# A macaron block on one core: the second block's x turned by DMAs and VectorE, and another order of the first units

## The chip, the cores and the metric

The kernel runs on one core of a Trainium2 chip. The metric is the device time of one execution in microseconds (us), and the median of several runs is compared.

The engines are TensorE (PE in the rows; its weight loads, LDWEIGHTS, are PEld), VectorE (DVE), ScalarE (ACT), GpSimd (POOL) and SyncE (SP), whose queue issues all DMAs here. Each engine works through its own instructions in order, and semaphores join them.

## The reference

```python
# x: (8, 256, 512) f32; w_gate, w_up: (1376, 512) and w_down: (512, 1376), ternary times one scale
def ffn(x):
    xf = x / 128
    inter = silu(xf @ w_gate.T) * (xf @ w_up.T)
    inter_q = trunc(clip(inter * 128, -128, 127)).astype(int8)
    return trunc(clip((inter_q @ w_down.T) * 128, -128, 127)).astype(int8)

x = x + 0.5 * ffn(layernorm(x))
x = x + attn(layernorm(x))      # attn(x) = x + softmax(q q^T / sqrt(256)) q, 8x8 at each of 512 positions
x = x + 0.5 * ffn(layernorm(x))
```

The attention works for each of the 512 last-axis positions on its own: 8 batch rows, 256 channels.

## The kernel before

The 2048 rows of x are 16 tiles of 128 tokens; four tiles make a block (512 tokens, NB = 4 blocks). Each of the two feed-forward halves (f = 0 before attention, f = 1 after) walks over the four blocks. `first` marks block 0 of f = 0, `last` the fourth block of either half.

**One block.** VectorE norms the four tiles: `ln_stats` and `ln_aggregate` (L926, L933), the root on GpSimd (`rstd`, L1382 and L1385), then `ln_apply` (L948) into `xn`. x must then be turned, so that its 512 features lie on partitions. ScalarE makes the high part (`t_xhi`, f32) and VectorE the low rest (`t_xlo`, f16). TensorE then works through IT = 11 *units* of 128 of the 1376 inner features. A unit is four *sweeps* of four matmuls over 512 columns: gate and up, each with the high part and the low part (L499; the low part uses a half-precision copy of the weights, `w_half`, made by GpSimd, L1400). A unit goes on through ScalarE's silu (L720), VectorE's product `intermediate` (L1025), ScalarE's sign (L727), VectorE's `double` (L1016) and two ScalarE copies (`keep_ints`, L733 and L742), which give the int8 product `q`. The down product (L516, 44 matmuls) needs q of all 11 units.

**Turning x.** There are two ways. In f = 0 TensorE turns it: `turn_x` (L428), 16 transposes between a block's last unit and its down product. In f = 1 (`flips`) SyncE sends 16 DMAs of 64 KB from `xn` to a buffer `x_quarters` (`move_x`, L351) once the norm is done. VectorE then turns the 32x32 squares with four `flip` instructions (L979). ScalarE and VectorE make the two parts from that (`keep_flipped_x`, L711, and `keep_flipped_rest`, L986). The flips stand in VectorE's program ahead of `intermediate` in units 7 to 10, and the first of them waits for all 16 DMAs.

**The start.** SyncE issues four x tiles and then the weights step by step: step i is 128 rows of gate and up and, two steps late, 128 columns of down. Every weight tile is turned on TensorE (L404) and copied by ScalarE (`keep_weight`, L694): 33 in all, and the down product of block 0 waits for the 33rd. TensorE begins with 13 matmuls without use (`keep_clock`, L584), turns step 0's weights and the four x tiles, and begins unit 0. The weights are turned two steps ahead of the units. GpSimd halves the weights in order. Between steps 1 and 2 it waits for `down_max`, which VectorE makes after the last low part of x (L1350), and reduces it over partitions (L1418). The half-precision copies of step 2 stand behind that on GpSimd.

After block 0's loads SyncE loads all weights again (`load_again`), for a check that blocks 1 to 3 of f = 0 carry out on ScalarE and VectorE (L811, L1054).

## Time and profile before

| | us |
|---|---|
| median of 3 runs | 485.2 (483.12 to 486.16) |
| the profiled execution's own time | 483.8 |
| its span, first to last instruction | 481.7 |
| TensorE busy | 465.0 |
| VectorE, ScalarE, GpSimd busy | 321.4, 346.1, 69.7 |

The profile shows one execution. Its own time is 2.1 us above the span, and 1.4 us below the median. Busy times are sums over the span; what a part of the kernel is worth is read from the part itself.

### The profile page before, as it was taken

To read this page: it belongs to the slowest core of one execution; us is meant where nothing else is said; L and a number is where in the kernel's file an instruction comes from. 1 tells how busy PE (TensorE), PEld (TensorE's weight loads), DVE (VectorE), ACT (ScalarE), POOL (GpSimd) and SP (SyncE) were. 2 spreads that over 40 slices of the span, in tenths; PEclk is the share of its full clock that TensorE was granted. 3 is DMA by queue.
4 is the path that set the end of the run, shared out by engine and by line. 5 is a ranking of instruction groups with operands and counts; after the bars stand their busy time and mean duration, and the time that the engine had idled before them with its cause. 6 is when DMAs were issued, how large, how long until landed. Compare 5 with 4: busy or idle time off the path is not lost.

```text
span 481.7 us, 7687 instructions
## 1 busy us (share of the span) xinstructions
PE 465.0 (97%) x2386; PEld 295.1 (61%) x2394; DVE 321.4 (67%) x678; ACT 346.1 (72%) x652; POOL 69.7 (14%) x136
## 2 busy tenths in 40 slices
PE   7999999999999999999899899999999999999994
PEld 4666655665665655654899666646655666555652
DVE  6456657778687857668798975477657664763334
ACT  3798777788688878796466546586668766876674
POOL 4332710500041001121121101000200020000000
PEclk9999999999999999999999999999999999999999
DMA  8992340322032300000000001202120202020002
GB/s 290 357 325 83 84 152 24 83 70 62 3 85 65 82 0 1 1 1 1 1 0 2 1 1 38 50 0 88 27 63 0 87 18 70 0 87 1 1 1 93
DMA packets 29381, 28.89 MB, mean 60 GB/s; under 512 B 3232, under 2 KB 19872, under 8 KB 29344
## 3 DMA queue, kind: packets, MB, share of 16 engines
q1 hardware_dynamic: 29344, 28.45, 19.4%
q8 instruction: 17, 0.28, 0.2%
q14 instruction: 20, 0.16, 0.1%
HBM read 21.10 MB, written 4.19 MB: 53 GB/s over the span
## 4 chain that ended last, share of the span: by engine, by line
PE 81%; DVE 6%; ACT 6%; issue 3%; SPq 2%; POOL 1%; DMA 0%; ACTq 0%; DVEq 0%; POOLq 0%
PE bank L499 58%; PE bank L516 11%; PE bank L590 3%; PE bank L638 2%; SPq L351 2%; PE bank L428 2%; PE bank L404 1%; DVE doubled L1016 1%; PE bank L584 1%; PE bank L615 1%; PE bank L628 1%; ACT inter L752 1%; ACT ints L733 1%; ACT signs L727 1%; ACT signs L754 1%
## 5 line engine op out<-in xcount | busy, mean ns | idle before, releaser
L1016 DVE SCALAR_TENSOR_TENSOR doubled<-signs,inter 128x512 int16<-128x512 int8 (+1 forms) x116 | 80.7, 696 | 62.6 <-ACT signs L727 41.0
L1025 DVE SCALAR_TENSOR_TENSOR inter<-bank,up_scale,inter 128x512 f32<-128x512 f32 (+1 forms) x86 | 64.1, 746 | 65.3 <-PE bank L499 57.7
L499 PE MATMUL bank<-t_xhi,t_wgate 128*128 128x512 f32 (+1 forms) x348 | 103.4, 418 | 0.9 <-ACT t_xhi L703 0.9
L720 ACT ACTIVATE inter<-bank,silu_scale 128x512 f32<-128x512 f32 (+1 forms) x88 | 60.5, 687 | 58.7 <-PE bank L499 55.7
L499 PE MATMUL bank<-t_xhi,t_wup 128*128 128x512 f32 (+1 forms) x348 | 98.1, 403 | 0.0
L499 PE MATMUL bank<-t_xlo,t_hgate 128*128 128x512 f16 (+1 forms) x348 | 89.7, 380 | 0.1
L499 PE MATMUL bank<-t_xlo,t_hup 128*128 128x512 f16 (+1 forms) x348 | 89.4, 379 | 0.0
L733 ACT ACTIVATE ints<-doubled 128x512 int8<-128x512 int16 (+1 forms) x116 | 72.7, 627 | 10.5 <-DVE doubled L1016 10.4
L499 PEld LDWEIGHTS bank<-t_xhi,t_wgate 128*128 128x128 f32 (+1 forms) x348 | 63.9, 186 | 18.3 <-ACT t_xhi L703 1.1
L499 PEld LDWEIGHTS bank<-t_xhi,t_wup 128*128 128x128 f32 (+1 forms) x348 | 64.5, 186 | 16.7
L727 ACT ACTIVATE signs<-inter 128x512 int8<-128x512 f32 (+1 forms) x86 | 53.3, 620 | 19.9 <-DVE inter L1025 19.6
L499 PEld LDWEIGHTS bank<-t_xlo,t_hup 128*128 128x128 f16 (+1 forms) x348 | 34.2, 100 | 40.5 <-issue 1.4
L516 PE MATMUL bank<-t_wdown,stage 128*128 128x512 bf16 (+1 forms) x258 | 56.9, 379 | 1.0 <-ACT stage L742 0.6
L499 PEld LDWEIGHTS bank<-t_xlo,t_hgate 128*128 128x128 f16 (+1 forms) x348 | 31.3, 100 | 41.8 <-issue 11.2
L742 ACT ACTIVATE stage<-ints 128x512 bf16<-128x512 int8 (+1 forms) x86 | 54.2, 630 | 2.7
L516 PEld LDWEIGHTS bank<-t_wdown,stage 128*128 128x128 bf16 (+1 forms) x264 | 25.4, 98 | 31.7 <-ACT stage L742 1.4
L1382 POOL TENSOR_TENSOR ln_ve<-ln_mv,eps 128x1 f32<-128x1 f32 (+1 forms) x21 | 7.9, 377 | 167.9 <-DVE ln_mv L933 160.2
L752 ACT ACTIVATE inter<-bank,down_scale 128x512 f32<-128x512 f32 x30 | 20.3, 676 | 5.8 <-PE bank L516 5.8
L1054 DVE SCALAR_TENSOR_TENSOR t_sign<-t_sign,scale_col,stage 128x512 int8<-128x512 int8 x33 | 24.2, 734 | 0.0
L1046 DVE SCALAR_TENSOR_TENSOR x_res<-ints,x_res 128x512 int8 (+1 forms) x30 | 20.7, 689 | 4.2 <-ACT ints L733 4.0
L926 DVE BATCH_NORM_STATS2 ln_st<-x_res 128x6 f32 (+1 forms) x28 | 18.6, 681 | 3.7 <-DMA x_res<-in_L_attn_x_dram 3.6
L811 ACT ACTIVATE t_sign<-stage 128x512 int8<-128x512 bf16 x33 | 20.3, 614 | 0.0
(105 smaller groups left out, 483.1 us busy)
## 6 DMA issues: line engine op xcount, KB each, us to landing
stage<-in_L_ffn_w_gate_dram SPq DMA_DIRECT2D x20, 256.0 KB, 6.0
stage<-in_L_ffn_w_up_dram SPq DMA_DIRECT2D x20, 256.0 KB, 4.1
stage<-in_L_ffn_w_down_dram SPq DMA_DIRECT2D x20, 256.0 KB, 4.5
out_dram<-x_res SPq DMA_DIRECT2D x15, 256.0 KB, 2.0
x_res<-in_L_attn_x_dram SPq DMA_DIRECT2D x3, 1024.0 KB, 9.3
stage<-xn SPq DMA_DIRECT2D x48, 64.0 KB, 2.0
x_res<-in_L_attn_x_dram SPq DMA_DIRECT2D x4, 256.0 KB, 3.4
stage<-in_L_ffn_w_gate_dram SPq DMA_DIRECT2D x2, 192.0 KB, 6.1
```

What stands on the lines that cost most here:

```text
L499: last = nc.tensor.matmul(to[0:isz[i], 0, :], w[:, k, P * i:P * i + isz[i]], m.xt[part][:, k, :], start=(opens and k == 0), stop=(closes a ...
L516: product = nc.tensor.matmul(bank[DOWN_BANK + st][:, 0, :], m.q[0:isz[i], i, P * st:P * st + P], m.wd[0:isz[i], i, :], start=(i == 0), sto ...
L720: nc.scalar.activation(inter[0:n, i % 2, :], bank[GATE_BANK + i % 2][0:n, 0, :], ACT.Silu, scale=silu_scale[0:n, i:i + 1] if m.ternary els ...
L727: nc.scalar.activation(signs[0:isz[i], i % 2, :], inter[0:isz[i], i % 2, :], ACT.Sign).then_inc(s.sign_done, 1)
L733: nc.scalar.activation(ints[0:n, p, :], doubled[0:n, p, :], ACT.Copy, scale=0.499).then_inc(s.int_ready, 1)
L742: nc.scalar.activation(m.q[0:isz[i], i, :], ints[0:isz[i], i % 2, :], ACT.Copy).then_inc(s.q_ready, 1)
L752: nc.scalar.activation(inter[:, p, :], y, ACT.Identity, scale=down_scale[:, 0:1] if m.ternary else 2 * ACT_SCALE)
L811: nc.scalar.activation(m.sign[:, i % 2, :], stage_upper[:, CHECK0 + i, :], ACT.Sign).then_inc(s.sign_ready, 1)
L1016: nc.vector.scalar_tensor_tensor(doubled[0:n, p, :], signs[0:n, p, :], -0.5, inter[0:n, p, :], ALU.mult, ALU.add).then_inc(s.doubled, 1)
L1025: nc.vector.scalar_tensor_tensor(inter[0:n, i % 2, :], bank[UP_BANK + i % 2][0:n, 0, :], up_scale[0:n, i:i + 1] if m.ternary else 2.0, int ...
L1046: nc.vector.scalar_tensor_tensor(x_res[:, tile, :], ints[:, p:p + 1, :], 0.5, x_res[:, tile, :], ALU.mult, ALU.add).then_inc(s.block_done, 1)
L1054: nc.vector.scalar_tensor_tensor(sign, sign, scale_col[:, bass.ds(slot, 1)], stage[:, CHECK0 + i, :], ALU.mult, ALU.not_equal, accum_out=v ...
```

## The change

- Block 1's x (the second block of f = 0) is turned as in f = 1: `flips` now holds for `first` too. SyncE gets a `move_x` ahead of its second loading of the weights, and `turn_x` at the end of block 0 goes away. VectorE's four flips stand around `intermediate` in units 8 and 9, two in each. The norm for block 1 begins at unit 2 instead of 3 and takes two tiles a unit.
- In f = 1 the next block's norm begins ahead of unit 0, with all four statistics at once, and the flips stand one unit or half a unit earlier.
- ScalarE loads silu's table as its first work.
- At the start only two x tiles are loaded ahead of step 0's weights. Units 0 and 1 are written out by hand (`first_units`): their sweeps are halved into 256 columns, the first for tiles 0 and 1 and the second for tiles 2 and 3, and the turning of tiles 2 and 3 stands between them. x of block 1 is loaded after step 2 instead of step 5.
- GpSimd's order of roots and halved weights follows that.

The core of the diff:

```diff
-            for st in range(ST):
+            for st in range(2):
                 sp.dma_start(x_res[:, st, :], x_tiles[:, st, :]).then_inc(tile_landed[st], 16)
             for i in range(IT):
+                if i == 1:
+                    for st in range(2, ST):
+                        sp.dma_start(x_res[:, st, :], x_tiles[:, st, :]).then_inc(tile_landed[st], 16)
                 n = isz[i]
                 for w, slot in ((w_gate, gate_slot + i), (w_up, up_slot + i)):
                     sp.dma_start(stage[0:n, slot, :], w[P * i:P * i + n, :]).then_inc(gate_up_landed[i], 16)
                 if i >= DOWN_LAG:
                     load_down(i - DOWN_LAG)
-                if i == IT // 2:
+                if i == 2:
                     load_x(1)
...
-            def move_x(blk):
+            def move_x(f, blk):
                 sp.wait_ge(s.ln_done, ST * (blk + 1))
...
             if m.ternary:
+                sp.wait_ge(s.turned_weight, place[CHECK0 + IT - 1] + 1)
+                sp.wait_ge(s.scales_ready, 2 * (CHECK0 + IT - up_slot))
+                move_x(0, 1)
                 for kind in range(3):
                     for i in range(IT):
+                        if kind == 0 and i == IT - ST:
+                            sp.wait_ge(s.x_flipped, ST)
                         load_again(kind, i)
...
-                at_least(pe, s.weight_ready, n - 3)
-                if m.ternary and n in (2, 3):
-                    pe.wait_ge(s.x_lo, n - 1)
+                if m.ternary and n < 6:
+                    at_least(pe, s.weight_ready, n - 1)
+                elif m.ternary and n < 8:
+                    pe.wait_ge(s.x_lo, n - 3)
+                else:
+                    at_least(pe, s.weight_ready, n - 3)
...
+            def turn_tile_at_start(st):
+
+                pe.wait_ge(s.ln_done, st + 1)
+                at_least(pe, s.x_lo, st - 1)
+                to = turn_bank(m, 0, st)
+                for k in range(KC):
+                    last = nc.tensor.transpose(to[:, k, :], xn[:, st, k::KC], ident[:, :])
+                last.then_inc(s.turned_x, 1)
+
+            def half_sweep(which, i, part, c, opens, closes):
+
+                w = m.w_half[which] if part else m.w[which]
+                cols = slice(c * 512 // 2, (c + 1) * 512 // 2)
+                to = bank[(UP_BANK if which else GATE_BANK) + i]
+                for k in range(KC):
+                    last = nc.tensor.matmul(to[:, 0, cols], w[:, k, P * i:P * i + P], m.xt[part][:, k, cols],
+                                            start=(opens and k == 0), stop=(closes and k == KC - 1))
+                if closes:
+                    last.then_inc(s.up_ready if which else s.gate_ready, 1)
+
+            def first_units():
+
+                turn_tile_at_start(0)
+                turn_weights(0)
+                turn_tile_at_start(1)
+                pe.wait_ge(s.x_hi, 2)
+                half_sweep(0, 0, 0, 0, True, False)
+                turn_weights(1)
+                pe.wait_ge(s.weight_ready, 2)
+                half_sweep(1, 0, 0, 0, True, False)
+                pe.wait_ge(s.weight_ready, 3)
+                half_sweep(0, 1, 0, 0, True, False)
+                pe.wait_ge(s.weight_ready, 4)
+                half_sweep(1, 1, 0, 0, True, False)
+                turn_tile_at_start(2)
+                pe.wait_ge(s.x_lo, 2)
+                for which in range(2):
+                    pe.wait_ge(s.half_ready, which + 1)
+                    half_sweep(which, 0, 1, 0, False, False)
+                turn_tile_at_start(3)
+                for which in range(2):
+                    pe.wait_ge(s.half_ready, which + 3)
+                    half_sweep(which, 1, 1, 0, False, False)
+                turn_weights(2)
+                pe.wait_ge(s.x_hi, ST)
+                half_sweep(0, 0, 0, 1, False, False)
+                half_sweep(1, 0, 0, 1, False, False)
+                pe.wait_ge(s.x_lo, ST)
+                half_sweep(0, 0, 1, 1, False, True)
+                half_sweep(1, 0, 1, 1, False, True)
+                turn_weights(3)
+                for which in range(2):
+                    half_sweep(which, 1, 0, 1, False, False)
+                    half_sweep(which, 1, 1, 1, False, True)
...
-                done = 1 if f and isinstance(j, int) and j == 0 else 0
+                done = 1 if f and isinstance(j, int) and j == 0 else 2 if first and m.ternary else 0
                 for i in range(done, IT):
-                    if first and m.ternary and i:
+                    if first and m.ternary:
                         turn_weights(i + 2)
                     gate_up(blk, i, first)
...
-                    if not flips(m, f):
+                    if not flips(m, f, first):
                         turn_x(blk + 1)
                     down(f, blk, first)
...
             if m.ternary:
-                keep_weights(0)
-                for st in range(ST):
-                    keep_x(0, st)
+                act.wait_ge(constants, 1)
+                load_table(ACT.Silu)
+                keep_x(0, 0)
+                keep_weight(gate_slot)
+                keep_x(0, 1)
+                keep_weight(up_slot)
                 keep_weights(1)
+                keep_x(0, 2)
+                keep_x(0, 3)
             else:
...
+            def stats_of_next(f, j):
+
+                for st in range(ST):
+                    ln_stats(NB * f + j + 1, st, bass.ds(ST * (j + 1) + st, 1))
+                ln_stats_made(f, NB * f + j + 1, ST - 1)
...
-                stats_at, apply_at = (3, 8) if first else (0, 6)
+                stats_at, apply_at = (2, 7) if first else (0, 6)
                 for i in range(IT - 1 if last else IT):
                     if first and m.ternary and i + 1 < IT:
                         scales(i + 1)
                     if first and i == stats_at:
                         dve.wait_ge(x_landed[1], 16 * m.loads)
-                    if flips(m, f) and not last:
-                        if i in (1, 2):
-                            ln_stats_made(f, blk + 1, 2 * i - 1)
-                        elif i >= IT - ST:
-                            flip(f, j, i - IT + ST)
-                    if not flips(m, f) and not last and stats_at < i <= stats_at + ST:
+                    if flips(m, f, first) and not last:
+                        if first and i - stats_at in (1, 2):
+                            ln_stats_made(f, blk + 1, 2 * (i - stats_at) - 1)
+                        elif not first and i == 0:
+                            stats_of_next(f, j)
+                        elif i in (IT - 3, IT - 2):
+                            flip(f, j, 2 * (i - IT + 3) + (0 if first else 1))
+                    if not flips(m, f, first) and not last and stats_at < i <= stats_at + ST:
                         ln_stats_made(f, blk + 1, i - stats_at - 1)
                     if f == 0 and not first and 2 <= i < 2 + ST:
...
-                        two_tiles_ahead(f, j, i)
-                    if not flips(m, f) and not last and i == IT - 2:
+                    if flips(m, f, first) and first and 0 <= i - stats_at < 4:
+                        two_tiles_ahead(f, j, i - stats_at)
+                    if flips(m, f, first) and first and i in (IT - 3, IT - 2):
+                        flip(f, j, 2 * (i - IT + 3) + 1)
+                    if flips(m, f, first) and not first and not last:
+                        if i == 0:
+                            for st in range(ST):
+                                ln_aggregate(st)
+                        elif i < 3:
+                            two_tiles_ahead(f, j, i + 1)
+                        elif i in (IT - 4, IT - 3):
+                            flip(f, j, 2 * (i - IT + 4))
...
+                stats_at_start(0)
+                stats_at_start(1)
+                apply_at_start(0)
+                apply_at_start(1)
+                stats_at_start(2)
+                stats_at_start(3)
+                keep_x_rest(0, 0)
+                apply_at_start(2)
+                keep_x_rest(0, 1)
+                apply_at_start(3)
+                keep_x_rest(0, 2)
+                keep_x_rest(0, 3)
...
-            rstd_ln(0)
+            rstd_ln(0, [0])
             if m.ternary:
-                halve_weights(range(2))
+                halve_weight(0, 0)
+            rstd_ln(0, [1, 2])
+            if m.ternary:
+                halve_weight(0, 1)
+                halve_weights([1])
                 pool.wait_ge(s.down_max, 1)
                 nc.gpsimd.partition_all_reduce(down_max[:, 1:2], down_max[:, 0:1], P, RMAX).then_inc(s.max_of_all, 1)
-                halve_weights(range(2, 9))
-            rstd_ln(1)
+                halve_weights(range(2, 6))
+                rstd_ln(1, [0])
+                halve_weights([6])
+                rstd_ln(1, [1, 2])
+                halve_weights(range(7, IT))
+            else:
+                rstd_ln(1)
             if m.ternary:
-                halve_weights(range(9, IT))
                 pool_mask(pool)
+                pool.wait_ge(s.x_flipped, ST)
                 pool.wait_ge(s.turned_weight, place[CHECK0 + IT - 1] + 1)
                 pool.wait_ge(s.scales_ready, 2 * IT)
                 clear_last_check_slot()
```

## Rows read from the trace of the kernel before

**Rows 1.** The page: TensorE's share (part 1), chain by engine (part 4).

```profile
PE 465.0 (97%) x2386; PEld 295.1 (61%) x2394; DVE 321.4 (67%) x678; ACT 346.1 (72%) x652; POOL 69.7 (14%) x136
...
PE 81%; DVE 6%; ACT 6%; issue 3%; SPq 2%; POOL 1%; DMA 0%; ACTq 0%; DVEq 0%; POOLq 0%
```

**Rows 2.** Timeline of all engines from the start: start, us, engine, line, operation [idle <-releaser].

```profile
7.79 0.86 PE L404 MATMUL bank<-ident_bf,stage 128*128 128x128 bf16 x8
...
8.48 2.15 PE L428 MATMUL bank<-ident,xn 128*128 128x128 f32 x16
...
9.41 2.07 ACT L703 ACTIVATE t_xhi<-bank 128x512 fp32r<-128x512 f32 x4
...
10.05 2.48 DVE L971 SCALAR_TENSOR_TENSOR t_xlo<-bank,t_xhi 128x512 f16<-128x512 f32 x4 [0.79 <-ACT t_xhi L703]
...
11.54 1.20 PE L499 MATMUL bank<-t_xhi,t_wgate 128*128 128x512 f32 x4 [0.91 <-ACT t_xhi L703]
...
13.09 0.21 DVE L1350 TENSOR_REDUCE down_max<-stage 128x1 f32<-128x64 f32 x1
...
14.30 0.61 POOL L1400 CAST t_hup<-t_wup 128x512 f16<-128x512 f32 x1
...
20.95 0.38 POOL L1418 PARTITION_ALL_REDUCE down_max<-down_max  x1 [6.04 <-issue]
20.99 0.88 PE L404 MATMUL bank<-ident_bf,stage 128*128 128x128 bf16 x12
...
22.70 1.04 PE L499 MATMUL bank<-t_xlo,t_hgate 128*128 128x512 f16 x4
```

**Rows 3.** The same view where attention ends: a sweep over 256 columns, and the next.

```profile
277.90 0.74 PE L437 MATMUL bank<-t_xhi,t_wgate 128*128 128x256 f32 x4 [0.21 <-ACT t_xhi L703]
...
278.48 1.10 PE L449 MATMUL bank<-t_xhi,t_wup 128*128 128x512 f32 x4
```

**Rows 4.** The same view of the first block, from its sixth unit to its end.

```profile
40.90 1.07 DVE L1016 SCALAR_TENSOR_TENSOR doubled<-signs,inter 128x512 int16<-128x512 int8 x1
...
51.97 0.75 DVE L1025 SCALAR_TENSOR_TENSOR inter<-bank,up_scale,inter 128x512 f32<-128x512 f32 x1 [1.47 <-PE bank L499]
...
57.43 0.57 ACT L694 ACTIVATE t_wdown<-bank 96x512 bf16<-96x512 bf16 x1
...
59.74 2.07 PE L428 MATMUL bank<-ident,xn 128*128 128x128 f32 x16
...
61.87 9.46 PE L516 MATMUL bank<-t_wdown,stage 128*128 128x512 bf16 x43
```

**Rows 5.** The same view of the second half's first two blocks: norm, moves, flips, down.

```profile
294.29 1.00 DVE L948 TENSOR_SCALAR xn<-x_res,ln_mv,ln_rs 128x512 f32<-128x512 f32 x2
...
295.31 11.41 SPq L351 DMA_DIRECT2D stage<-xn  x16
...
308.20 1.10 DVE L979 STREAM_TRANSPOSE xn<-stage 128x512 f32<-128x512 f32 x1 [2.99 <-DMA stage<-xn]
...
317.26 4.27 PE L516 MATMUL bank<-t_wdown,stage 128*128 128x512 bf16 x19
...
322.14 5.36 PE L516 MATMUL bank<-t_wdown,stage 96*128 96x512 bf16 x24 [0.60 <-ACT stage L742]
...
345.11 10.28 SPq L351 DMA_DIRECT2D stage<-xn  x16
...
356.86 1.10 DVE L979 STREAM_TRANSPOSE xn<-stage 128x512 f32<-128x512 f32 x1 [1.85 <-DMA stage<-xn]
...
359.96 1.10 DVE L979 STREAM_TRANSPOSE xn<-stage 128x512 f32<-128x512 f32 x1
```

**Rows 6.** Stretches (start:end), TensorE's busy time first, granted clock as PEclk.

```profile
234.00:236.00 2.00, 0.63 (x6) 0.63 (x7) 1.96 (x7) 0.89 (x2) 0.00 (x0) 1.00 0.00 0
...
474.00:475.00 1.00, 0.61 (x6) 0.30 (x4) 0.61 (x1) 1.00 (x4) 0.00 (x0) 1.00 0.20 72
...
479.00:480.00 1.00, 0.00 (x0) 0.00 (x0) 0.00 (x0) 0.00 (x0) 0.00 (x0) 0.65 0.47 148
```

More of the change, by code:

```diff
@@ L219, in quarters, with turn_bank @@
             return bank[i][:, 0, :].rearrange("p (g k) -> p g k", k=P)
+        def turn_bank(m, blk, st):
+            at_start = m.ternary and isinstance(blk, int) and blk == 0
+            return quarters(TURN_BANKS[st % 2 if at_start else st])
         def prep_bank(m, n):
-            b = bank[PREP_BANK + n % 4][:, 0, :]
+            b = bank[PREP_BANK + (n % 2 if m.ternary and n < 4 else n % 4)][:, 0, :]
             return (b.bitcast(BF16)[:, 0:512] if m.ternary else b).rearrange("p (g k) -> p g k", k=P)
@@ L265, in at_least, with flips, turned_blocks, moved_blocks @@
                 eng.wait_ge(semaphore, value)
-        def flips(m, f):
-            return m.ternary and f == 1
+        def flips(m, f, first):
+            return m.ternary and (f == 1 or first)
+        def turned_blocks(m, blk):
+            return blk - 1 if m.ternary and not (isinstance(blk, int) and blk == 0) else blk
+        def moved_blocks(f, j):
+            return j + 1 + f
         def part_of(st):
@@ L366, in sync_program @@
                 if m.ternary:
-                    move_x(NB + j + 1)
+                    move_x(1, NB + j + 1)
                 store(j)
@@ L476, in gate_up @@
                     sweeps = [(gate, hi), (up, hi)]
-                elif first and i < 2:
-                    sweeps = [(gate, hi), (up, hi), (gate, lo), (up, lo)]
                 elif first:
@@ L503, in gate_up @@
                         last.then_inc(s.up_ready if which else s.gate_ready, 1)
-                    if first and m.ternary and i == 0 and part == hi:
-                        turn_weights(2 if which else 1)
             def down(f, blk, first):
@@ L519, in part @@
                     return product
-                if flips(m, f):
+                if flips(m, f, first):
                     for st in range(2):
-                        pe.wait_ge(s.down_copied, ST * (blk - 1) + st + 1)
+                        at_least(pe, s.down_copied, ST * (blk - 1) + st + 1)
                         part(st, range(IT - 1))
@@ L655, in tensor_program @@
                 keep_clock(13)
-                turn_weights(0)
-                turn_x(0)
+                first_units()
             else:
@@ L842, in ffn_block @@
                         return
-                    if flips(m, f) and i == IT - 1:
+                    if flips(m, f, first) and i == IT - 1:
                         keep_flipped_x(f, j, 0)
@@ L853, in ffn_block @@
                         sign_of_slot(j, i)
-                if not flips(m, f):
+                if not flips(m, f, first):
                     keep_x(blk + 1, 0)
@@ L943, in ln_apply @@
                 dve.wait_ge(s.ln_rstd, len(PARTS) * blk + (part or part_of(st)))
-                if m.ternary and not isinstance(blk, int) or m.ternary and blk >= NB:
+                if m.ternary:
                     at_least(dve, s.x_lo, ST * blk)
@@ L1075, in ffn_block @@
                     intermediate(blk, i)
-                    if not flips(m, f) and not last and stats_at < i <= stats_at + ST:
+                    if not flips(m, f, first) and not last and stats_at < i <= stats_at + ST:
                         ln_aggregate(i - stats_at - 1)
@@ L1081, in ffn_block @@
                         check_slot(j, i - 1)
-                    if not flips(m, f) and not last:
+                    if not flips(m, f, first) and not last:
                         if stats_at <= i < stats_at + ST:
@@ L1100, in ffn_block @@
                     double_inter(blk, i)
-                    if flips(m, f) and not last and i < 4:
-                        two_tiles_ahead(f, j, i)
-                    if not flips(m, f) and not last and i == IT - 2:
+                    if flips(m, f, first) and first and 0 <= i - stats_at < 4:
[10 more added lines that the diff above has]
+                            flip(f, j, 2 * (i - IT + 4))
+                    if not flips(m, f, first) and not last and i == IT - 2:
                         for st in range(IT - 1 - apply_at, ST):
@@ L1115, in ffn_block @@
                     for st in range(ST):
-                        if flips(m, f):
+                        if flips(m, f, first):
                             keep_flipped_rest(blk + 1, st)
@@ L1376, in pool_program, with rstd @@
             s = m.s
-            def rstd(aggregated, eps_added, ready, ve, mv, rs, j):
-                for n, (lo, hi) in enumerate(PARTS):
+            def rstd(aggregated, eps_added, ready, ve, mv, rs, j, parts=range(len(PARTS))):
+                for n in parts:
+                    lo, hi = PARTS[n]
                     pool.wait_ge(aggregated, ST * j + hi)
```

59 lines of the change are left out of this document (32 added, 27 removed).

## The prediction

> **What bounds the kernel now.** I read the page first. TensorE is busy 97% of the span, and 81% of the chain that ended last lies on it [rows 1]. So a microsecond counts only if TensorE stands still or has work taken away. VectorE, ScalarE and the DMAs count where they make it wait. Then I followed the timeline at the three places that the change touches.
>
> *The start* [rows 2]. TensorE turns step 0's weights at 7.79, turns four x tiles in 2.15 us, waits 0.91 for the high parts, begins unit 0 at 11.54 and reaches the turning of step 4's weights at 20.99. From 11.54 on it is dense. On GpSimd the reduction over partitions begins at 20.95 after 6.04 us in which the engine waited for nothing that the profile shows. It had come free at 14.91 (14.30 and 0.61), long after `down_max` was made at 13.09 + 0.21 = 13.30. Unit 2's low gate sweep, which needs the half-precision weights queued behind that reduction, begins at 22.70.
>
> *The end of block 0* [rows 4]. `turn_x` holds TensorE from 59.74, the down product from 61.87 for 9.46 us, so block 1 begins at 71.33.
>
> *The flips of f = 1* [rows 5]. In its first block the norm ends at 295.29 (294.29 and 1.00) and SyncE issues 16 DMAs in 11.41 us. The first flip begins at 308.20, 12.9 us after the norm. One block later it is 11.75 us (345.11 to 356.86). From there a flip, a product, ScalarE's sign and a doubling take 3.10 us a unit (356.86 to 359.96). In the first block the flips come late for TensorE: it waits 0.60 us before 322.14 for the last q.
>
> **Part 1, the first two units.** TensorE is free at 7.79 as before, since the 13 matmuls without use stay. It turns tile 0 (2.15 / 4 = 0.54 us), step 0's weights (8.48 - 7.79 = 0.69) and tile 1: 9.56. ScalarE's copy of tile 1's high part takes 2.07 / 4 = 0.52, so the first half sweep starts at about 10.1 instead of 11.54: 1.4 us earlier. But two tiles are still to be turned (2 x 0.54 = 1.07). Halving the sweeps isn't free either: four matmuls over 256 columns took 0.58 us from start to start (277.90 to 278.48) [rows 3], where a whole sweep takes (5.36 / 24) x 4 = 0.89 by the pitch of the down product [rows 5]. For the eight high sweeps in halves that is at most 16 x 0.58 - 8 x 0.89 = 2.2 us for all 16 halves, and nothing at the low end. I take 0.5, near the low end, since the pair measured had a wait just ahead of it. So 10.1 + 9.45 + 1.07 + 0.5 = 21.1 against 20.99: **nothing gained** (from -0.4 to +1.8).
>
> The table load of silu goes off ScalarE's way at the start. TensorE doesn't wait for silu there, so it counts nothing; if it did, the load would be one ScalarE instruction.
>
> Step 2's half-precision weights come later, however. `down_max` stands on VectorE behind the last low part of x, which now needs tile 3. TensorE turns that after four high half sweeps, step 1's weights, tile 2 and two low half sweeps: 10.1 + 4 x 0.53 + 0.55 + 0.54 + 0.9 + 0.54 = 14.75. ScalarE's part is 0.6 and VectorE's 2.48 / 4 = 0.62 [rows 2], which gives 16.0. `down_max` followed the last low part by 13.30 - 12.53 = 0.8 us before, so it is ready at 16.8 instead of 13.30. GpSimd is free by then and waits for it. If the 6.04 us begin only then, the reduction ends at 16.8 + 6.04 + 0.38 = 23.2 and the first copy 0.6 later, at 23.8. TensorE wants it at 21.1 + 0.7 + 0.95 = 22.75. Unit 2's low sweep thus starts at 23.8 instead of 22.70: **+1.1 us**. If the 6.04 us run while GpSimd waits, this is 0; if TensorE starts slower, the two overlap and don't add. I keep 0 to +2.
>
> x of block 1 comes sooner on the queue (after step 2). SyncE's issues and the loads ran ahead of TensorE by several steps; I count nothing, and up to +1 if step 3 lands late.
>
> **Part 2, block 0's end.** Removed: `turn_x`, 61.87 - 59.74 = **-2.1 us** of TensorE. Added: 16 DMAs on SyncE, four flips on VectorE (1.10 each), and ScalarE and VectorE read `xn` instead of a bank at about the same price.
>
> When does the moved x land? The second pair of tiles is normed after the doubling of unit 5. That began at 40.90 before, with statistics ahead of it that are now elsewhere, and took 1.07 beside GpSimd's work; I take 41.2 for its end. Two tiles take 1.00 [rows 5], so the norm ends at 42.2, and with the 1.1 us of part 1 at 43.3. Adding 11.75 to 12.9 us, x has landed at M = 55.0 to 56.2. VectorE stands at the first flip, *ahead of* unit 8's product, for which the sweep was ready at 51.97 + 1.1 = 53.1. So the flip makes it wait for M, and all that follows in unit 8, 9 and 10 hangs on M:
>
> - flip 0 at M, flip 1 at M + 3.10;
> - then a flip (1.02), unit 10's scales (0.7) and flip 2 at M + 4.85, flip 3 at M + 7.95;
> - ScalarE signs unit 9 at M + 6.6 and only then copies the 33rd weight tile (0.57 [rows 4]): done at M + 7.8;
> - the last q comes as long after flip 3 as in f = 1 (flip 3 at 308.20 + 3 x 3.10 = 317.5, q at 322.14: 4.6 us), plus 0.5 for the weight copy in ScalarE's queue: M + 13.0;
> - after the last q, 24 matmuls of the down product are left, 5.36 us [rows 5]: block 1 begins at M + 18.4.
>
> TensorE has finished unit 10 at 59.74 + 1.1 = 60.8 and stands until M + 7.8 = 62.8 to 64.0 for the 33rd weight tile: 2.0 to 3.2 us. It then does 20 matmuls in 4.3 us and waits about 0.9 more for the last q. Block 1 begins at 73.4 to 74.6 instead of 71.33: +2.1 to +3.3, with part 1's 1.1 in it. I take +2.7. So the 2.1 us that `turn_x` gave up are more than spent, and the break-even is M = 52.9.
>
> SyncE's second load of the weights now waits behind `move_x` and, from its eighth DMA on, behind the flips. Its user is the check in block 1, more than 10 us later, so nothing. GpSimd's waits for the flips stand behind its last weight copies: nothing.
>
> **Part 3, f = 1.** The norm ends about 3.5 us (one unit) earlier in each of its three blocks, so the moves land before the first flip is due and the 0.60 us go. The four statistics (0.68 us each) stand ahead of unit 0's product, whose buffer TensorE wants back two units later: covered by some 1 us. But flips 2 and 3 now both fall between unit 8's doubling and unit 9's product. Laid out with the times above, the last q comes 4.4 us after unit 10, and the 20 matmuls that cover it take 4.3. So I take 0.15 us of waiting in each of three blocks: -0.6 + 0.45 = **-0.15**, from -0.6 to +1.5.
>
> **Sum.** +2.7 - 0.15 = +2.55. On the profiled execution's 483.8 that is 486.3. That execution lies 1.4 below the median of the runs shown, so I forecast **487.7** as a median, +0.5%. About 1% (4.9 us) is what a measurement of this kernel can tell from no change, so this is "no change".
>
> **The rivals.**
>
> *The moves land in time.* Were M below 52.9 - 2.2 = 50.7, VectorE would not wait. Block 0's end would then save the whole 2.1 us: +1.1 - 2.1 - 0.15 = -1.15, and if GpSimd's 6.04 us are hidden too, about -2.3: 482.9 to 484.1 as a median. For it speaks only that 64 KB is little to move. Against it: 16 issues in 10.28 us, three times alike in f = 1 [rows 5]. The Trainium skill, "DMA: Bandwidth & Descriptors", section "Issuing engines are not separate DMA queues", says that the sequencer's time to start a DMA is usually small relative to the DMA itself. By that rule this rival would hold; here the trace speaks against it, since the issues take 10 us and the flip begins about 1.5 us after the last of them. Chance 0.2.
>
> *The clock falls in the new wait.* TensorE would stand 2 to 3 us, and once more 0.9. In 234 to 236 it stood for 1.4 of 2 us and was granted the full clock. After its last work in 474 to 475, the clock was granted at 0.65 in 479 to 480, so it had fallen to the lower of its two levels (1.2 of 2.4 GHz) within that stretch [rows 6]. The new wait lies between the two cases. If the clock falls, the 20 matmuls that follow take up to 8.6 us instead of 4.3. 0.9 of that is covered by the wait for q, and part of the other 24 follow at the lower level, +1 to +3: +4.4 to +6.4 beyond the forecast's +2.55. As a median that is 492.1 to 494.1, **slower by 1.4 to 1.8%**. It decides if the stretch behind the wait has a granted clock under 1. The Trainium skill, "TensorE: Matmul & The Clock Gate", section "HAM oscillation", tells of matmul kernels that start again at half rate after a wait for DMAs. Chance 0.12.
>
> *The flips don't take the place of `turn_x`* (the wait of VectorE isn't on TensorE's way, because units 9 and 10 have slack): block 0 then ends near 71.3, even with before: 485.0 to 486. Chance 0.1, since the down product needs all 33 weight copies and q of every unit.
>
> **How the numbers follow.** Forecast 0.58 (485.5 to 490), in time 0.2, clock 0.12, slack 0.1. The range 482.0 to 491.5 takes in the first, nearly all of the second and the fourth, and leaves the clock's case out. Faster by over 1% (below 480.3) needs more than every saving together, 0.04. Slower by over 1% (above 490.1) is the clock's case, with a little of the forecast's upper end: 0.15. Within 1%: 0.81.
>
> **What the changed profile would show.** Right: unit 0 begins at about 10.1, step 4's weights near 21; GpSimd's reduction begins 6 us after a `down_max` at about 16.8, and unit 2's low gate sweep waits for it. No `turn_x` after block 0. The first flip idles until the moves have landed, at about 55 to 56; TensorE stands 2 to 3 us for ScalarE's weight copy before the down product, and block 1 begins at 73.4 to 74.6. In f = 1 no wait for moved x. Wrong: the first flip begins before unit 8's product is due, or TensorE goes from unit 10 into the down product without a gap, or the granted clock dips there.

## The result, and the profile after

The changed kernel took 488.5 us in the median (487.49 to 489.69, 6 runs), the kernel before 485.2 (483.12 to 486.16) beside it: ratio 1.0088, 95% interval 1.0068 to 1.0107, so slower: by 3.4 us between the medians, by 0.9% in the ratio of the runs. Forecast were 487.7, a range of 482.0 to 491.5, and a difference too small to be told from no change; the runs do tell it. The forecast's time holds, in part by luck: a cost that it put at the start didn't come, x landed later than it said, and the clock fell, which it had left out. These errors partly cancel.

The profiled execution took 489.69 us, the slowest of the six; its span is 487.9. The page, parts 1 and 4, beside [rows 1]:

```profile
PE 466.4 (96%) x2410; PEld 296.3 (61%) x2410; DVE 326.0 (67%) x682; ACT 344.6 (71%) x652; POOL 68.7 (14%) x136
...
PE 79%; DVE 8%; ACT 6%; issue 3%; SPq 2%; DMA 0%; POOL 0%; ACTq 0%; DVEq 0%; POOLq 0%
```

TensorE is busy about as long as before (466.4 against 465.0), but its share of the chain falls from 81% to 79% and VectorE's rises from 6% to 8%. That points to a new place where TensorE waits for VectorE.

The timeline of the start, beside [rows 2] (columns as there):

```profile
10.21 0.74 PE L471 MATMUL bank<-t_xhi,t_wgate 128*128 128x256 f32 x4 [0.69 <-ACT t_xhi L778]
...
16.93 0.21 DVE L1464 TENSOR_REDUCE down_max<-stage 128x1 f32<-128x64 f32 x1
...
20.96 0.87 PE L429 MATMUL bank<-ident_bf,stage 128*128 128x128 bf16 x12
...
21.64 1.18 PE L577 MATMUL bank<-t_xhi,t_wgate 128*128 128x512 f32 x4
...
21.86 0.38 POOL L1541 PARTITION_ALL_REDUCE down_max<-down_max  x1 [7.94 <-issue]
...
22.85 1.04 PE L577 MATMUL bank<-t_xlo,t_hgate 128*128 128x512 f16 x4
```

Unit 0 begins at 10.21, step 4's weights at 20.96 against 20.99: the halved sweeps gained nothing, as forecast. `down_max` is made at 17.14 (16.93 and 0.21; forecast 16.8). But the reduction begins 4.72 us after that (21.86 - 17.14), not 6.04, and unit 2's low gate sweep starts at 22.85 instead of 22.70: +0.15, not +1.1.

The timeline of block 0's second half and its end, beside [rows 4]:

```profile
32.49 0.24 DVE L1013 BATCH_NORM_AGGREGATE ln_mv<-ln_st 128x2 f32<-128x6 f32 x2
...
38.27 0.19 POOL L1497 TENSOR_TENSOR ln_ve<-ln_mv,eps 128x2 f32<-128x2 f32 x1 [8.65 <-issue]
...
39.31 1.57 DVE L1028 TENSOR_SCALAR xn<-x_res,ln_mv,ln_rs 128x512 f32<-128x512 f32 x2 [2.35 <-POOL ln_rs L1500]
...
43.92 1.58 DVE L1028 TENSOR_SCALAR xn<-x_res,ln_mv,ln_rs 128x512 f32<-128x512 f32 x2
...
45.60 11.01 SPq L368 DMA_DIRECT2D stage<-xn  x16
...
58.05 1.09 DVE L1059 STREAM_TRANSPOSE xn<-stage 128x512 f32<-128x512 f32 x1 [5.41 <-DMA stage<-xn]
...
59.82 1.16 PE L577 MATMUL bank<-t_xhi,t_wup 128*96 128x512 f32 x4 [1.21 <-DVE inter L1111]
...
65.03 0.57 ACT L769 ACTIVATE t_wdown<-bank 96x512 bf16<-96x512 bf16 x1
...
65.66 11.37 PE L592 MATMUL bank<-t_wdown,stage 128*128 128x512 bf16 x44 [3.81 <-ACT t_wdown L769]
...
76.68 1.29 PE L577 MATMUL bank<-t_xhi,t_wgate 128*128 128x512 f32 x4
```

Read it from the bottom up. The down product waited 3.81 us for ScalarE's 33rd weight copy (65.03), and took 11.37 instead of 9.46. The copy stands in ScalarE's queue behind unit 9's sign, which hangs on the first flip at 58.05. That flip stood 5.41 us for the moved x, and it stands ahead of unit 8's product (TensorE's 1.21 at 59.82 is the same wait). The moves began at 45.60, when the norm ended. And the norm was late: the statistics of the first two tiles were aggregated at 32.73, but GpSimd began their root only at 38.27, after 8.65 us in which it waited for nothing that the profile shows. VectorE waited 2.35 for it.

Block 1's first gate sweep begins at 76.68. Before, the same row stood at 70.98:

```profile
70.98 1.29 PE L499 MATMUL bank<-t_xhi,t_wgate 128*128 128x512 f32 x4
```

**Block 0 became 5.7 us longer.**

The granted clock (PEclk) in three stretches, columns as in [rows 6]:

```profile
66.00:67.00 1.00, 1.00 (x4) 0.30 (x2) 1.00 (x2) 0.97 (x3) 0.01 (x1) 0.50 0.83 279
68.00:69.00 1.00, 1.00 (x4) 0.37 (x3) 0.49 (x1) 0.92 (x2) 0.00 (x0) 0.50 0.79 234
70.00:72.00 2.00, 2.00 (x11) 0.93 (x10) 1.33 (x3) 1.56 (x3) 0.00 (x0) 1.00 1.01 377
```

Half from 66 to 69, 0.80 from 69 to 70, full again from 70, and 0.99 or more in each microsecond from 55 to 66, the wait included. So the clock fell to the lower level right behind the wait, 0.3 us after the down product had begun, and some 3.4 us of the product ran at it. In the second half, beside [rows 5]:

```profile
314.34 2.09 DVE L1059 STREAM_TRANSPOSE xn<-stage 128x512 f32<-128x512 f32 x2
...
322.73 9.77 PE L592 MATMUL bank<-t_wdown,stage 128*128 128x512 bf16 x44
...
332.15 1.29 PE L577 MATMUL bank<-t_xhi,t_wgate 128*128 128x512 f32 x4
```

and before:

```profile
327.15 1.29 PE L499 MATMUL bank<-t_xhi,t_wgate 128*128 128x512 f32 x4
```

The norm ends 17 us ahead of the first flip (at 297.73), the flips wait for no move, and TensorE goes into the down product without the 0.60 us. First block: 48.56 us (283.59 to 332.15) against 49.25 before (277.90 to 327.15): -0.69; each of the next two +0.09 (49.11 against 49.02). The last block, which prepares no next one, is as long as before. Net -0.5, forecast -0.15. The rest of the difference between the two spans, 1.0 us, lies behind the last instruction of VectorE, where the output's DMAs end.

### The profile page after: what moved, and what is told of

It reads as the page before. It is cut to its first block, busy times and chain, and to the rows that moved or that the text cites. A ratio compares the mean times of both kernels' runs of the same rounds, so it can differ in the third digit from the quotient of the medians.

```text
span 487.9 us, 7736 instructions
## 1 busy us (share of the span) xinstructions
PE 466.4 (96%) x2410; PEld 296.3 (61%) x2410; DVE 326.0 (67%) x682; ACT 344.6 (71%) x652; POOL 68.7 (14%) x136
## 4 chain that ended last, share of the span: by engine, by line
PE 79%; DVE 8%; ACT 6%; issue 3%; SPq 2%; DMA 0%; POOL 0%; ACTq 0%; DVEq 0%; POOLq 0%
PE bank L577 55%; PE bank L592 12%; PE bank L666 3%; PE bank L714 2%; SPq L368 2%; DVE doubled L1102 1%; PE bank L453 1%; PE bank L660 1%; PE bank L471 1%; PE bank L691 1%; DVE inter L1111 1%; PE bank L704 1%; ACT inter L827 1%; ACT signs L802 1%; ACT inter L795 1%
## 5 line engine op out<-in xcount | busy, mean ns | idle before, releaser
L1111 DVE SCALAR_TENSOR_TENSOR inter<-bank,up_scale,inter 128x512 f32<-128x512 f32 (+1 forms) x86 | 64.0, 745 | 56.9 <-PE bank L577 53.0
L577 PE MATMUL bank<-t_xhi,t_wgate 128*128 128x512 f32 (+1 forms) x340 | 101.1, 419 | 0.0
L577 PE MATMUL bank<-t_xhi,t_wup 128*128 128x512 f32 (+1 forms) x340 | 95.8, 403 | 1.2 <-DVE inter L1111 1.2
L577 PE MATMUL bank<-t_xlo,t_hgate 128*128 128x512 f16 (+1 forms) x340 | 87.7, 380 | 0.0
L577 PE MATMUL bank<-t_xlo,t_hup 128*128 128x512 f16 (+1 forms) x340 | 87.3, 379 | 0.0
L577 PEld LDWEIGHTS bank<-t_xhi,t_wup 128*128 128x128 f32 (+1 forms) x340 | 63.0, 185 | 18.0 <-DVE inter L1111 1.7
L577 PEld LDWEIGHTS bank<-t_xhi,t_wgate 128*128 128x128 f32 (+1 forms) x340 | 62.5, 186 | 17.1
L592 PE MATMUL bank<-t_wdown,stage 128*128 128x512 bf16 (+1 forms) x264 | 60.0, 387 | 3.8 <-ACT t_wdown L769 3.8
L1028 DVE TENSOR_SCALAR xn<-x_res,ln_mv,ln_rs 128x512 f32<-128x512 f32 (+1 forms) x32 | 17.8, 584 | 4.9 <-POOL ln_rs L1500 4.8
```

The costliest lines, as they stand in the source:

```text
L577: last = nc.tensor.matmul(to[0:isz[i], 0, :], w[:, k, P * i:P * i + isz[i]], m.xt[part][:, k, :], start=(opens and k == 0), stop=(closes a ...
L592: product = nc.tensor.matmul(bank[DOWN_BANK + st][:, 0, :], m.q[0:isz[i], i, P * st:P * st + P], m.wd[0:isz[i], i, :], start=(i == 0), sto ...
L1111: nc.vector.scalar_tensor_tensor(inter[0:n, i % 2, :], bank[UP_BANK + i % 2][0:n, 0, :], up_scale[0:n, i:i + 1] if m.ternary else 2.0, int ...
```

## The experiments

My theory after the result: x comes late because GpSimd's second idle stretch holds the norm, products queue behind the first flip's wait, and the clock falls behind TensorE's. The rivals: the flips' own work on VectorE, the new start, or the clock by itself. The 13 matmuls without use at the start take 4.53 to 5.71 us from run to run and shift all that follows. So block 1's start and the norm's end are given from the beginning of unit 2's first gate sweep (21.68 before, 21.64 after). Each group of runs had its own runs of the kernel before beside it (medians 484.1 to 485.2); the ratios are against these.

| kernel | median us | ratio to before (95%) | norm ends, from unit 2 | first flip | wait before down | block 1, from unit 2 |
|---|---|---|---|---|---|---|
| before | 485.2 | | | | 0 | 49.30 |
| after | 488.5 | 1.0068 to 1.0107 | 23.9 | 58.05 | 3.81 | 55.04 |
| after again | 488.2 | 1.0050 to 1.0101 | 22.3 | 56.94 | 4.04 | 54.04 |
| block 0 by TensorE | 484.0 | 0.9981 to 1.0012 | | | 0 | 50.79 |
| reduction late | 486.0 | 1.0007 to 1.0044 | 20.8 | 55.07 | 2.99 | 51.97 |
| matmuls in the wait | 487.5 | 1.0048 to 1.0100 | 22.2 | 56.33 | 0.82, 0.42 | 52.88 |
| flips behind products | 481.3 | 0.9925 to 0.9960 | 22.4 | 57.41 | 0 | 47.44 |
| the same, reduction late | 481.6 | 0.9922 to 0.9964 | 20.8 | 57.94 | 0, 0.42 | 47.72 |
| f = 1 alone | 484.0 | 0.9960 to 1.0001 | | | 0 | 49.04 |
| start and f = 1 | 483.0 | 0.9948 to 0.9987 | | | 0 | 49.33 |
| maximum early (one run) | 487.2 | | 22.3 | 56.47 | 4.22 | 53.85 |

**Block 0's x back to TensorE.** The edit, shortened:

```diff
-return m.ternary and (f == 1 or first)
+return m.ternary and f == 1          # and no move_x(0, 1), no waits for those flips
```

> Only the second block's x goes back to TensorE; the new start and the second layer's earlier norm stay. If the loss sits where block 0 waits for the moved x, block 1 begins within 0.5 us of the kernel before (71.3 to 71.8), the second layer gives back 0.4 to 0.5, and the time is 484.3 to 485.5 (ratio 0.998 to 1.001). If the new start (halves of 256 tokens, the maximum later, the reduction later) is what costs, 3 us or more stay: 487.5 to 488.5.

484.0, ratio 0.9996: the loss is gone. So it lay in block 0's turning, not in the start or f = 1. Block 0 is still 1.5 us longer than before (50.79 against 49.30). GpSimd's new order puts the last roots ahead of step 7's halved weights, and in this kernel they wait for statistics that come one tile a unit (until 43.83). TensorE's row for unit 7's low gate sweep ends that wait:

```profile
45.74 1.04 PE L574 MATMUL bank<-t_xlo,t_hgate 128*128 128x512 f16 x4 [1.12 <-POOL t_hgate L1510]
```

**The reduction behind the second block's root.** The edit, shortened:

```diff
-pool.wait_ge(s.down_max, 1); partition_all_reduce(...)     # ahead of step 2's halved weights
+                                                           # the same two lines behind step 8's
-if first and i == 5 and m.ternary:                         # VectorE's copies of its result
+if first and i == IT - 1 and m.ternary:
```

> GpSimd's reduction goes behind the second block's root and step 8's halves, and the copies that need it to VectorE's last step, so that no code load stands in the norm. If the second load made the norm late: norm ends 42.2 to 42.6 instead of 45.5, the moved x lands at 54.6 to 55.2 instead of 58.05, TensorE waits 1.5 to 2.2 instead of 3.8 ahead of the down products, block 1 begins 73.2 to 73.6 at the full clock (75 to 75.5 if the clock falls all the same), time 484.8 to 485.2 (486.5 to 487). If the flips' own 4.3 us on VectorE are the price, or the norm was late for another reason, the time stays at 488 to 489.

The timeline of this kernel:

```profile
32.61 0.24 DVE L1013 BATCH_NORM_AGGREGATE ln_mv<-ln_st 128x2 f32<-128x6 f32 x2
...
32.93 0.19 POOL L1497 TENSOR_TENSOR ln_ve<-ln_mv,eps 128x2 f32<-128x2 f32 x1 [3.20 <-DVE ln_mv L1013]
...
40.99 1.59 DVE L1028 TENSOR_SCALAR xn<-x_res,ln_mv,ln_rs 128x512 f32<-128x512 f32 x2
...
48.06 0.38 POOL L1546 PARTITION_ALL_REDUCE down_max<-down_max  x1 [5.76 <-issue]
...
55.07 1.11 DVE L1059 STREAM_TRANSPOSE xn<-stage 128x512 f32<-128x512 f32 x1 [4.34 <-DMA stage<-xn]
...
62.71 11.37 PE L592 MATMUL bank<-t_wdown,stage 128*128 128x512 bf16 x44 [2.99 <-ACT t_wdown L769]
...
73.73 1.28 PE L577 MATMUL bank<-t_xhi,t_wgate 128*128 128x512 f32 x4
```

With nothing of another kind ahead of it, the root begins 0.08 us after the aggregation ends (32.93 against 32.85) instead of 5.54. The norm ends at 42.58, the first flip starts at 55.07, TensorE waits 2.99 instead of 3.81, and the median is 2.5 us lower (486.0; the intervals don't overlap). The wait is longer than the 1.5 to 2.2 that I had expected, since TensorE reaches it earlier (at 59.7 instead of 61.9), and the clock still falls, to 0.50 from 63 to 66. The run also moves VectorE's copies of the reduction's result (0.8 us). They aren't what the norm gained: from the end of the first pair of tiles to the start of the second it is 3.1 us here (37.86 to 40.99) and in the second profile of the changed kernel (39.22 to 42.27). So the late root is shown as a part of the loss, but not all of it: 0.25% remains.

The idle stretch was to be seen before the change. The view by source line of the kernel *before*, for the root of block 1 (durations in ns, first and last start in us):

```profile
L1382 POOL TENSOR_TENSOR ln_ve<-ln_mv,eps x3: 186/188/189, 50.0 to 51.8; 128x1 f32<-128x1 f32 x2, 128x2 f32<-128x2 f32 x1
L1382 POOLq MODIFY_POOL_CONFIG  x2: 5/5/5, 42.5 to 42.5; - x2
...
  issue: 7.6, 1
```

POOLq is GpSimd's sequencer. Two configuration entries stand at 42.5, the same two that the changed kernel has at 13.9 ahead of its reduction, and the first addition follows at 50.0 after 7.6 us of "issue" idle. The reduction at 20.95 [rows 2] had cost one such stretch; the first addition behind it costs a second one. Before the change nobody was waiting for it.

**Matmuls without use in the wait.** The edit, shortened:

```diff
 if first:
+    pe.wait_ge(s.weight_ready, SLOTS - 1); keep_clock(14, at=bank 7)
     pe.wait_ge(s.weight_ready, SLOTS)
```

> 14 matmuls into an idle bank stand ahead of block 0's down products, so TensorE works through most of its 3.8 us wait; nothing is released by them. They add work that the reference doesn't need and change no value. If the half clock from 66 to 69 comes from that wait: granted clock 1.00 there, down products 9.5 to 10.0 instead of 11.4, 1.3 to 1.9 us less: 486.6 to 487.2. If the clock has another cause, or the last q (70.5) sets the end in either case: 488 to 489.

TensorE's timeline, then the clock:

```profile
59.97 3.19 PE L663 MATMUL bank<-ident_bf 128*128 128x512 bf16 x14
...
63.97 4.49 PE L595 MATMUL bank<-t_wdown,stage 128*128 128x512 bf16 x20 [0.82 <-ACT t_wdown L772]
...
68.89 5.36 PE L595 MATMUL bank<-t_wdown,stage 96*128 96x512 bf16 x24 [0.42 <-ACT stage L820]
...
73.90 1.29 PE L577 MATMUL bank<-t_xhi,t_wgate 128*128 128x512 f32 x4
```

```profile
66.00:67.00 1.00, 1.00 (x6) 0.41 (x5) 0.18 (x1) 1.00 (x3) 0.00 (x0) 1.00 1.04 401
68.00:69.00 1.00, 0.58 (x4) 0.11 (x2) 0.71 (x2) 0.97 (x3) 0.00 (x0) 1.00 1.05 406
```

The clock stays at 1.00, and the down product takes 4.49 and 5.36 around a wait of 0.42 for the last q. From the first flip to block 1 it is now 17.57 us (73.90 - 56.33); with the clock falling it was 18.63 in both profiles of the changed kernel. So the half clock costs 1.1 us here, because part of it lies where the last q would have been late anyway. The median is 1.0 lower, a little above what I had expected, and the two intervals overlap; the clock rows and the 17.57 carry this point.

**The flips behind the products.** The edit, shortened, partly in words:

```diff
-elif i in (IT - 3, IT - 2): flip(...)            # flip 0 ahead of unit 8's product, 1 to 3 around it and unit 9's
+if first and i == IT - 2: flip 0, flip 1         # after unit 9's double
+if first and i == IT - 1: flip 2 | double | flip 3
 # ScalarE: the last sign and q ahead of keep_flipped_x
```

> The four flips of block 0 stand behind steps 8 and 9's products on VectorE (two after step 9, two around step 10), and ScalarE takes the last sign and q ahead of x; the norm stays late and the moved x still lands at 58. If the price is that products queue behind the first flip's wait (5.4 us), TensorE doesn't wait for step 10's bank (1.2) nor for the last weights (3.8), the clock stays, and block 1 begins 69.5 to 71.5: time 481.5 to 483.5. If the lateness of x itself is the price (x is usable some 8 us after it lands, 66 to 67, and then the last products wait), block 1 begins 74 or later: 485.5 to 488.

The timeline of this kernel:

```profile
43.28 11.41 SPq L368 DMA_DIRECT2D stage<-xn  x16
...
57.41 2.09 DVE L1065 STREAM_TRANSPOSE xn<-stage 128x512 f32<-128x512 f32 x2
...
58.91 9.67 PE L592 MATMUL bank<-t_wdown,stage 128*128 128x512 bf16 x44
...
59.40 0.72 DVE L1117 SCALAR_TENSOR_TENSOR inter<-bank,up_scale,inter 96x512 f32<-96x512 f32 x1
...
60.03 1.11 DVE L1065 STREAM_TRANSPOSE xn<-stage 128x512 f32<-128x512 f32 x1
...
68.23 1.28 PE L577 MATMUL bank<-t_xhi,t_wgate 128*128 128x512 f32 x4
```

Moves (43.28) and norm are as late as in the changed kernel, and VectorE does the same four flips. But units 8 and 9 have gone ahead, x has landed when the first flip is due (no idle time at 57.41), and TensorE goes from unit 10 into the down product at 58.91 without a gap. Block 1 begins at 68.23: 47.44 from unit 2, 1.9 less than before, about what `turn_x` took (2.07). 481.3 us beside 484.1 of the kernel before is faster than both kernels, and a little better than I expected. So the flips' work is hidden; what cost 6 to 7 us against this run (the clock's fall included) was **their place in VectorE's order**, ahead of products that needn't wait for x. ScalarE's last sign and q moved with them; their share wasn't measured alone.

**Both: flips behind the products, reduction late.**

> The order of the run with the flips behind the products, and GpSimd's reduction late as well, so the norm ends some 3 us earlier and the moved x lands near 55. If the order alone was the price, TensorE has no wait left that an earlier x could end, and the time is that of the order alone, 480.8 to 481.8. If the late norm costs something of its own, it is 1 us or more less: 480.3 or lower.

481.6, ratio 0.9943 like the run before it. With the flips in this order, an earlier norm (20.8 instead of 22.4 from unit 2) is worth nothing. The 0.42 in the table is a wait for the last q, which here stands behind VectorE's copies of the reduction's result. This settles the order of the causes: the late x counts only through the products that stand behind the flips.

**f = 1 alone, and the start.** The first is the kernel before with `stats_of_next`, the aggregation in unit 0 and the earlier flips. The second is the changed kernel with block 0 by TensorE, and statistics, norm and GpSimd's roots in the order of before.

> The kernel before with the second layer's edit alone (statistics of all four tiles in step 0, norm in steps 1 and 2, flips in steps 7 to 9). By the forecast it removes the 0.60 us wait ahead of the down products once and adds 0.1 to 0.15 to each of three or four blocks: 0.1 to 0.5 less than before, ratio 0.999 to 1.000. If the four statistics in step 0 hold the products back, ratio 1.001 to 1.003.

> The new start and the second layer's edit, with block 0's x turned by TensorE and its norm in the steps and in GpSimd's order of the kernel before; against the run with the second layer's edit alone it leaves the start. If the start costs 1.1 us as the forecast had it, ratio 1.001 to 1.003; if it costs nothing that can be measured, as step 2's beginning at 21 to 21.7 has it, 0.998 to 1.000; if halves of 256 tokens gain, 0.997 or lower. Against the run with the flips behind the products it leaves TensorE's turn of 2.1 us: 2.0 to 2.6 us above that run's 481.3.

484.0 and 483.0. Neither is slower than before, and the second is faster (its interval ends at 0.9987). The difference of 1.0 us, which would be the start's gain, isn't resolved, as the intervals overlap. What the runs exclude is the start's cost of +1.1 that the forecast carried. Against the run with the flips behind the products (481.3) the second is 1.7 slower, a little less than the 2.0 to 2.6 that I had expected.

The profile of f = 1 alone shows one thing more. In the attention TensorE waits 1.99 us, until 235.15, and behind that the granted clock is 0.50 from 236 to 238. In the kernel before it waits just as long, until 235.37, and the clock stays at 1.00. From block 1 to the second half the one takes 208.45 us (70.74 to 279.19) and the other 206.92 (70.98 to 277.90), so this fall cost 1.5.

**The maximum early.** `down_max` moved ahead of the last three low parts of x on VectorE, one run.

> VectorE takes the maximum of down's rows two norm applications earlier, some 2 us ahead of 17. If all of the load of the reduction's code runs behind the wait for that maximum (some 4.7 to 6 us), the reduction begins 2 us earlier, near 19.5 to 20; if a part ahead of the wait and a part behind it, it begins at the later of GpSimd's free time plus 6 and the maximum plus 4.7: 20. If 7.9 us run from the moment GpSimd is free (13.9) whatever the maximum does, it stays at 21 to 22.

```profile
12.00 0.22 DVE L1457 TENSOR_REDUCE down_max<-stage 128x1 f32<-128x64 f32 x1 [1.02 <-DMA stage<-in_L_ffn_w_down_dram]
...
20.49 0.38 POOL L1541 PARTITION_ALL_REDUCE down_max<-down_max  x1 [7.44 <-issue]
```

`down_max` is made at 12.22, before GpSimd is free (13.05), yet the reduction begins at 20.49, after 7.44 us of idle time. That is no less than in profiles in which GpSimd reaches the instruction ahead of `down_max` (6.51 to 8.20). So the stretch runs from the moment at which GpSimd reaches the instruction, whether or not it must wait for `down_max` then. That is why the forecast's +1.1 didn't come.

**The changed kernel again.**

> The changed kernel once more, unchanged, since its profiled execution was the slowest of six and its second load the longest seen. If that execution is not typical: GpSimd idle 6.7 to 7.7 us ahead of the second block's root (8.65 there), the norm ends 22 to 22.5 us after unit 2 begins (23.9 there), block 1 begins 53.5 to 54 us after it (55.4 there), the clock falls to 0.5 behind the wait all the same. If it is typical, these stay at 8.6, 23.9 and 55.4.

```profile
36.61 0.19 POOL L1497 TENSOR_TENSOR ln_ve<-ln_mv,eps 128x2 f32<-128x2 f32 x1 [7.08 <-issue]
...
56.94 1.10 DVE L1059 STREAM_TRANSPOSE xn<-stage 128x512 f32<-128x512 f32 x1 [5.95 <-DMA stage<-xn]
...
64.78 11.14 PE L592 MATMUL bank<-t_wdown,stage 128*128 128x512 bf16 x43 [4.04 <-ACT t_wdown L769]
...
75.57 1.28 PE L577 MATMUL bank<-t_xhi,t_wgate 128*128 128x512 f32 x4
```

The first profile was untypical: here GpSimd's second stretch is 7.08 instead of 8.65, the norm ends 22.3 from unit 2 instead of 23.9, as in three more profiles with this order of GpSimd (22.2 to 22.4), and block 1 begins at 54.04 instead of 55.04 (by the rows; the 55.4 of the expectation is a slip), a little above the expected 53.5 to 54. Block 0 is thus typically 4.7 us longer than before. Less the 0.5 of f = 1 that is 4.2, where this run's medians differ by 3.8 (488.2 and 484.4).

## Why the prediction was right or wrong

- **The start: place right, +1.1 wrong.** Unit 0, step 4's weights and `down_max` came within 0.4 us of the forecast. The reduction's 6.04 us don't begin only when `down_max` comes: they run beside the wait. The forecast had named this case, with nothing lost, and taken the other. Unit 2's low sweep was 0.15 late.
- **When x lands: the step that failed.** "Two tiles take 1.00, so the norm ends at 42.2" took the root for free. It has a second idle stretch of GpSimd ahead of it (6.8 to 8.7 us, 7.6 in the profile of before), which was no term of the sum; it holds the root for 3.7 to 5.5 us after the statistics are there. The norm ended at 43.9 to 45.5, and x had landed at 56.9 to 58.05 instead of 55.0 to 56.2. With the reduction moved away the norm ended at 42.58 and x landed at 55.07. A second term was too small as well: the last two tiles took 1.58 us, not 1.00, with the root in time too (40.99 and 1.59). From the end of the norm to the first flip it was 12.5 to 13.2 us, against 11.75 to 12.9 in the forecast: right, or just above.
- **From there to block 1: mechanism right.** Flip 1 came at M + 3.10, flip 3 at M + 7.79 (M + 7.95), the weight copy was done at M + 7.55 (M + 7.8). The forecast's M + 18.4 counts to the end of the down product; block 1's first sweep begins 0.35 before that, so M + 18.05. With the clock held it was 17.57: 0.5 too much. TensorE's wait was 3.8 to 4.0 instead of 2 to 3.2, since x came later. Unit 10 was late as well, but not by the start's 1.1: its up sweep waited 1.0 to 1.2 us for a bank that unit 8's product held, a wait which the forecast didn't have.
- **The clock: a rival came true at another price.** It had a chance of 0.12. The clock fell in every profile with a wait of 2.99 to 4.22 us, and a dip there was one of the signs that the forecast had named against itself. The Trainium skill, "TensorE: Matmul & The Clock Gate", section "HAM oscillation", tells of matmuls that start again at half rate after a wait for DMAs; the trace agrees (0.50 behind the wait of 3.81, which hangs on the moves). But I priced it at +4.4 to +6.4; the run that kept the clock puts it at 1.1. The half clock lasted some 3.4 us, not the 8.6 of the first 20 matmuls and part of the next, and some of the lost time was waiting anyway. The case that the forecast set against a fall, 1.4 us of standing in 234 to 236, was in full a wait of 1.99 us, and behind the same wait in the profile of f = 1 alone the clock did fall.
- **The rival "the moves land in time"** is false here: the 16 issues took 11.0 us, the first flip began 1.4 us after the last of them (45.60 + 11.01 to 58.05), and VectorE stood 5.4 to 6.0 us. **The rival "slack"** is false too: TensorE waited.
- **f = 1: right.** No wait for moved x, -0.69 in the first block and +0.09 in the next two (forecast -0.60, and +0.15 in each of the three).
- **The sum.** Forecast +2.55. In the typical profile x lands 35.4 us after unit 2 begins (56.94 - 21.53), where the forecast had 33.8 (55.6, the middle of 55.0 to 56.2, less 21.8): +1.6. Half of this is the norm, which ends at 22.3 instead of 21.5 (43.3 - 21.8): the late root and the longer norm of the two tiles, less the start's 1.1. The other half is the way from the norm to the flip, 13.1 instead of the middle of the forecast's 11.75 to 12.9. The chain behind it gives -0.5, the clock +1.1. From unit 2 the forecast's block 0 was +2.55 too (33.8 + 18.05 - 49.30); with these 2.2 it is 4.75, and it measured 4.74. With f = 1 that is +4.2, against 3.4 to 3.8 between the medians and 0.75 to 0.88% (3.6 to 4.3 us) in the ratios. That the median was missed by only 0.8 us is in part luck: the start's 1.1, which didn't come, stood in for most of the late root.
- **What the forecast didn't ask:** whether the flips have to stand ahead of the products at all. It took VectorE's order as given and named where the waits would fall; with another order the same change is 2.8 us faster than the kernel before.

## What to carry to other kernels

When an engine with a queue of its own gets an instruction that waits for DMAs, ask first what is queued behind it, and put it behind everything that doesn't need the data: here that was worth 6 to 7 us of 488, while ending the norm 1.5 to 3 us earlier was worth some 2.5 in the bad order and nothing in the good one. When a step is moved earlier, look for idle time ahead of each of its instructions in the profile of before, on every engine that takes part, also where nobody waits for it yet. A wait that is left over on TensorE has to be priced with the granted clock behind it, here 1.1 to 1.5 us a fall.

## What the runs showed of the hardware

- After a reduction over partitions, the first addition of two tensors on GpSimd sat through a second idle stretch: 6.76 to 8.65 us in the profiles that keep that order, and none beyond the wait for its operand when the reduction stood behind it (0.08 us after the operand). Copies directly behind the reduction had none (21.86 and 0.38, next copy at 22.13). The Trainium skill, "GPSIMD Engine Reference", section "Instruction dispatch", says that the first call of freshly loaded code costs about 6 us more, with no instruction visible in the profile. The stretch ahead of the reduction agrees in kind and at its low end (5.76 with the reduction late, 6.04 before), but reached 7.94 in the changed kernel and 8.20 with block 0 by TensorE; why it varies stays open.
- That time runs from when GpSimd reaches the instruction: with `down_max` made at 12.22 or 17.14 the reduction began at 20.49 and 21.86, 7.44 and 7.94 after GpSimd was free.
- Of TensorE's clock: after waits of 2.99 to 4.22 us the granted clock was 0.50 for about 3.4 us of the work that followed; with 3.2 us of matmuls without use in the wait, and 0.82 and 0.42 left of it, it was 1.00 throughout. After a wait of 1.99 us in the attention it fell in one profile and stayed at 1.00 in another.
